# One pool of eight PSUM banks, whole folded transposes and new orders in a ViT tower kernel

## Chip, cores and metric

The kernel runs as one program on all 8 cores of a Trainium2 chip. Each core works on 4 of the 32 images and no core talks to another. The metric is the device time in microseconds (us) of the slowest core; lower is better.

## What is computed

```python
h = patches @ W + b                        # 32 images, 441 tokens of 768 numbers, E = 256
x = layernorm(h)
adj = 32 nearest tokens of each token      # d2 = |x|^2 + |y|^2 - 2 x.y, diagonal excluded, top_k
q, k, v = split(x @ Wqkv)                  # 8 heads of 64
attn = softmax(where(adj, q @ k.T * 64**-0.5, -inf))
h = h + (attn @ v) @ Wout + bout
x = layernorm(h)                           # then a slice attention (64 slices for each head)
w = softmax((x @ W_x + b_x) @ W_slice + b_slice) / temp)
tok = w.T @ (x @ W_fx + b_fx) / (w.sum + 1e-5)
out = softmax(tok W_q (tok W_k).T * scale) @ (tok W_v)
h = h + (w @ out) @ W_out + b_out
```

## The kernel before

All large products are split: an operand is held as an fp16 high part and an fp16 low part, and a product is high x high, high x low and low x high, summed in PSUM. A core's 441 tokens are three tiles of 128 and a tail of 57 (held as 64).

Work of one image, in order: `tok` (patches to tokens), `turn_z` (transposes of the normalised tokens), `norms` and `gram` (distances), 4 rounds of MAX8 and MATCH_REPLACE8 on VectorE for the neighbours of each tile, a mask, `qk` and `vals`, then 14 steps of attention, then `pv` (4 pairs of heads), `proj`, `turn_z2`, `logits`, `fxs`, `tokens`, the small slice attention (`token_tr`, `token_q`, `token_scores`, `attn_tr`, `blend`, `mixes`) and `outputs`. The stages of two or three images are woven into each other.

A step `(i, s)` of attention covers one pair of heads (X and Y) and one tile of tokens. TensorE writes two banks of scores (`scores`, L841, L842). VectorE adds the mask and takes the row minimum (L2099) and frees the banks. ScalarE takes the exponential with its sum (`exps`, L1474), VectorE the reciprocal (L2107), GpSimd and ScalarE scale X and Y (L2833, L1482). ScalarE writes the high parts (`high_parts`, L1491), GpSimd the low parts (`low_parts`, L2845), into one of two `parts` buffers. SyncE then issues a transposing DMA for the high parts (`turn_high`) and one for the low (`turn_low`) into `probsT`, from which `pv` reads (L904, L908; L865, L872 for the last image). In the first three images, steps 3 and 10 are folded: the 64-wide tail tokens of an even pair of heads and of the following odd pair lie in the two halves of the partitions. There `turn_part` issues two DMAs for each of high and low, one for each half (L454), four in a folded step; every other step takes two (L451; L449 in the last image, whose layout is another).

Each engine runs a list of such functions, written out by hand in one order; an engine works strictly down its list, waits on semaphores, and a function that waits holds up all behind it. SyncE's list also holds the loads of patches (`load`, L413), the transposes of slice weights (`turn_sw`, L477, L480) and the stores.

PSUM has eight banks in three fixed groups. `front` is a ring of two banks, for `tok`, `zT`, `x2`, `gram`, `q`, `k` and `v`; `rest` is a ring of two, for `pv`, `proj`, `z2T`, `logit`, `fx` and all that follows; four `scores` banks go two by two to even and odd steps. In a ring the n-th product takes bank n mod 2, and TensorE waits ahead of it until the product two before it has been read out:

```python
def before(self, kind, img, k):
    n = self.at[kind, img, k] - len(self.banks)
    return self.slots[n] if n >= 0 else None
```

Most products are read out twice: ScalarE takes the high part (L1450 for q), then VectorE subtracts it from the bank to get the low part (L1977), and only then is the bank free. A `scores` step `s` waits until VectorE has read step `s - 2`. `keep_warm` (L696) puts products of 512 columns whose result nobody reads on TensorE, in 12 places of its list, 43 in all.

Of the kernel before, what the change touches and what calls it, by code (L numbers as in the profile page):

```python
# [11 lines left out]
E = 256  # L12
# [96 lines left out]
class Ring:  # L109

    def __init__(self, banks, sems, slots, fills):
        self.banks, self.slots, self.sems, self.fills = banks, slots, sems, fills
        self.at = {slot: n for n, slot in enumerate(slots)}
        self.per = {kind: sum(1 for s in slots if s[0] == kind and s[1] == 0) for kind, _, _ in slots}

    def bank(self, kind, img, k):
        return self.banks[self.at[kind, img, k] % len(self.banks)]
# [23 lines left out]
FRONT_SLOTS = [  # L143
    ("tok", 0, 0), ("tok", 0, 1), ("tok", 0, 2), ("tok", 0, 3), ("zT", 0, 0), ("tok", 1, 0), ("zT", 0, 1),
# [36 lines left out]
def build(nc, xt, wtok, btok, wqkv, wout, bout, wfx, bfx, wxT, bx, wslice, bslice, temp,  # L181
# [5 lines left out]
    with ctx:  # L187
# [173 lines left out]
        def turned_count(i, s):  # L361

            n = sum(1 + (j < LAST and step_place(j, r)[1] is None)
                    for j in range(i + 1) for r in range(STEPS if j < i else s + 1) if r % 2 == s % 2)
            return 16 * n
# [9 lines left out]
        def cols_of(t):  # L375
            return slice(t * P, (t + 1) * P)
# [2746 lines left out]
```

## Time and profile before

| | us |
|---|---|
| median of 2 runs | 389.07 (388.19 to 389.95) |
| the profiled execution, its own time | 389.1 |
| its span, slowest core (core 2) | 387.3 |
| its span, fastest core (core 6) | 379.4 |
| TensorE busy, core 2 | 348.0 |
| VectorE busy | 298.3 |
| ScalarE busy | 284.8 |
| GpSimd busy | 269.4 |

The span is that of one core, from its first to its last instruction; the time of an execution is that of the slowest core and what lies around it, 1.8 us here. Busy time of TensorE holds the tail of each product's pipeline, so that even a product that is followed closely by the next seems to last longer than the pitch at which they start.

### The profile page before, as it was taken

To read this page: it belongs to the slowest core of one execution; us is meant where nothing else is said; L and a number is where in the kernel's file an instruction comes from. 1 tells how busy PE (TensorE), PEld (TensorE's weight loads), DVE (VectorE), ACT (ScalarE), POOL (GpSimd) and SP (SyncE) were. 2 spreads that over 40 slices of the span, in tenths; PEclk is the share of its full clock that TensorE was granted. 3 is DMA by queue.
4 is the path that set the end of the run, shared out by engine and by line. 5 is a ranking of instruction groups with operands and counts; after the bars stand their busy time and mean duration, and the time that the engine had idled before them with its cause. 6 is when DMAs were issued, how large, how long until landed. Compare 5 with 4: busy or idle time off the path is not lost.

```text
span 387.3 us, 9378 instructions; the slowest of 8 cores (379.4 to 387.3 us)
## 1 busy us (share of the span) xinstructions
PE 348.0 (90%) x3063; PEld 216.5 (56%) x3063; DVE 298.3 (77%) x844; ACT 284.8 (74%) x634; POOL 269.4 (70%) x354
## 2 busy tenths in 40 slices
PE   8679898798689999998969999999998999798885
PEld 3454774343257764645738765666664664655654
DVE  1266999799998989998947969999899966536432
ACT  4272569989999998887848789898899988344140
POOL 5576777978768797986546898696879997056200
PEclk9698999999999999999989999999999999899999
DMA  7994202898657356448683525958687389500501
GB/s 178 233 305 143 62 3 52 157 144 173 114 115 154 75 97 135 91 91 138 141 132 73 96 51 100 145 77 132 105 157 121 74 151 149 85 0 2 125 19 47
DMA packets 137056, 43.03 MB, mean 111 GB/s; under 512 B 123340, under 2 KB 135344, under 8 KB 137008
## 3 DMA queue, kind: packets, MB, share of 16 engines
q1 hardware_dynamic: 136576, 41.65, 56.1%
q10 hardware_dynamic: 432, 0.79, 0.9%
q8 instruction: 25, 0.41, 0.5%
q14 instruction: 23, 0.19, 0.2%
HBM read 11.25 MB, written 1.81 MB: 34 GB/s over the span
## 4 chain that ended last, share of the span: by engine, by line
PE 56%; DMA 10%; DVE 8%; ACT 7%; SPq 6%; issue 6%; POOL 6%; DVEq 0%; ACTq 0%; POOLq 0%
PE front L724 8%; DMA probsT<-parts 8%; PE rest L659 5%; PE rest L661 5%; PE rest L660 5%; PE rest L904 5%; PE scores L841 4%; PE front L659 4%; POOL parts L2845 4%; PE front L660 3%; PE front L661 3%; SPq L454 3%; SPq L449 3%; ACT probs L1474 2%; DMA patches<-xt 2%
## 5 line engine op out<-in xcount | busy, mean ns | idle before, releaser
L2845 POOL TENSOR_TENSOR parts<-probs,parts 128x441 f16<-128x441 f32 x112 | 113.1, 1034 | 23.5 <-DMA probsT<-parts 12.1
L1474 ACT ACTIVATE probs<-probs,nmx 128x441 f32<-128x441 f32 x112 | 72.9, 655 | 3.8 <-DVE nmx L2099 3.7
L2099 DVE CUSTOM_DVE_ANT_0 probs<-scores,mask 128x441 f32<-128x441 f32 x112 | 64.1, 612 | 3.8 <-ACT mask L1435 1.3
L1491 ACT ACTIVATE parts<-probs 128x441 f16<-128x441 f32 x112 | 57.5, 566 | 1.8 <-DMA probsT<-parts 1.8
L2833 POOL TENSOR_SCALAR probs<-probs,rec 128x441 f32<-128x441 f32 x56 | 35.7, 640 | 22.1 <-DVE rec L2107 18.5
L2068 DVE MATCH_REPLACE8 score<-top,score 128x441 f32<-128x441 f32 x64 | 38.3, 603 | 0.1
L2066 DVE MAX8 top<-score 128x8 f32<-128x441 f32 x64 | 37.8, 609 | 0.4
L1482 ACT ACTIVATE probs<-probs,rec 128x441 f32<-128x441 f32 x56 | 36.5, 656 | 0.9 <-DVE rec L2107 0.8
L724 PE MATMUL front<-wtok_h,patches_h 128*128 128x256 f16 (+1 forms) x120 | 27.8, 286 | 5.1 <-POOL patches_l L2785 1.9
L724 PE MATMUL front<-wtok_l,patches_h 128*128 128x256 f16 (+1 forms) x120 | 27.6, 284 | 0.0
L724 PE MATMUL front<-wtok_h,patches_l 128*128 128x256 f16 (+1 forms) x120 | 27.6, 284 | 0.0
L659 PE MATMUL front<-zT_h,wqkv_h 128*128 128x441 f16 x64 | 22.5, 352 | 5.0 <-DVE q_l L1977 4.0
L2785 POOL TENSOR_TENSOR patches_l<-patches,patches_h 128x768 f16<-128x768 f32 (+1 forms) x13 | 20.2, 1550 | 5.5 <-ACT patches_h L1395 5.5
L904 PE MATMUL rest<-probsT,v_h 128*64 128x441 f16 x144 | 18.9, 369 | 5.3 <-DMA probsT<-parts 4.0
L661 PE MATMUL front<-zT_h,wqkv_l 128*128 128x441 f16 x64 | 22.4, 350 | 0.0
L660 PE MATMUL front<-zT_l,wqkv_h 128*128 128x441 f16 x64 | 22.4, 350 | 0.0
L1474 ACT ACTIVATION_READ_ACCUMULATOR probs<-probs,nmx 128x1 f32 x112 | 21.4, 191 | 0.0
L659 PE MATMUL rest<-wout_h,oT_h 128*128 128x256 f16 x64 | 18.1, 283 | 0.4 <-DVE oT_l L1977 0.2
L1499 ACT ACTIVATE oT_h<-rest 128x441 f16<-128x441 f32 (+2 forms) x16 | 8.6, 537 | 13.0 <-PE rest L908 8.4
L661 PE MATMUL rest<-wout_h,oT_l 128*128 128x256 f16 x64 | 18.0, 282 | 0.0
L660 PE MATMUL rest<-wout_l,oT_h 128*128 128x256 f16 x64 | 18.0, 282 | 0.0
L1977 DVE TENSOR_TENSOR oT_l<-rest,oT_h 128x441 f16<-128x441 f32 (+2 forms) x16 | 9.9, 616 | 9.4 <-ACT oT_h L1499 9.4
(316 smaller groups left out, 1146.7 us busy)
## 6 DMA issues: line engine op xcount, KB each, us to landing
patches<-xt SPq DMA_DIRECT2D x10, 384.0 KB, 4.5
probsT<-parts SPq DMA_TRANSPOSE x124, 3.1
out<-h SPq DMA_DIRECT2D x3, 384.0 KB
probsT<-wqkv SPq DMA_DIRECT2D x1, 1024.0 KB, 9.0
patches<-xt SPq DMA_DIRECT2D x3, 192.0 KB, 4.6
probsT<-wqkv SPq DMA_DIRECT2D x1, 512.0 KB, 9.2
probsT<-wfx SPq DMA_DIRECT2D x1, 512.0 KB, 8.1
probsT<-wxT SPq DMA_DIRECT2D x1, 512.0 KB, 8.8
```

Of the source, the lines that this page charges most:

```text
L659: mm(out_, lhs[0], rhs[0], start=first, stop=False)
L660: mm(out_, lhs[0], rhs[1], start=False, stop=False)
L661: return mm(out_, lhs[1], rhs[0], start=False, stop=last)
L724: last = mm(bank_[r, 0:E], x, w[:, k, :], start=(k == n == 0), stop=(k == KT - 1 and n == 2))
L904: mm(bank_[own, 0:TOKENS], head_values(v_, m, p, j), probsT[:, p % 2, x, WHOLE[j] + m, 0:TOKENS], start=(n == m == 0), stop=False)
L1474: A_(probs[probs_place(i, s)][:, j, :], probs[probs_place(i, s)][:, j, :], ACT.Exp, scale=-1.0, bias=nmx[:, n:n + 1], accum_out=den[:, n:n ...
L1482: A_(own, own, ACT.Copy, scale=rec[:, n:n + 1]).then_inc(odd_scaled, 1)
L1491: A_(parts[s % 2][:, 0, j * NP:j * NP + TOKENS], probs[probs_place(i, s)][:, j, :], ACT.Copy).then_inc(part_high, 1)
L2066: V.max(out=top8[:, t, :], in_=tile).then_inc(knn_step[t], 1)
L2068: V.match_replace(out=tile, in_to_replace=top8[:, t, :], in_values=tile, imm_value=TAKEN)\
L2099: V.tensor_tensor_reduce(out=probs[probs_place(i, s)][:, j, :], in0=score_banks[2 * (s % 2) + j][:, 0:TOKENS], in1=mask[i % 2][:, t, 0:TOK ...
L2845: G_.tensor_tensor(parts[s % 2][:, 1, own], probs[probs_place(i, s)][:, j, :], parts[s % 2][:, 0, own], ALU.subtract)\
```

## The change

1. In the first three images `probsT` has one row of 896 columns for each block: the even pair's tiles and tail in columns 0 to 447, then the odd pair's tail in 448 to 511 and its tiles from 512. The two tails lie side by side, so that a folded step is turned by one DMA of 128 partitions for the high parts and one for the low. `pv` of an odd pair reads 448 columns in place of 441, and `proj` looks for the tail ahead of the tiles.
2. The three groups of banks become one pool of eight. A list `SLOTS` gives each product its bank by number, scores (X, Y) and the products of the setup included. Ahead of a product TensorE waits for whoever had that bank last.
3. `high_parts(i, s)` waits in addition until `low_parts(i, s - 2)` is done.
4. The lists of all five engines are put in another order. 43 `keep_warm` products stay, in other places: 19 stood behind `tokens(3)` and 13 do after the change; 10 stand between `turn_z2(2, 0)` and `proj(3, 0)`, where none stood.

```diff
-class Ring:
+class Banks:
     def __init__(self, banks, sems, slots, fills):
+        self.home = {slot[:3]: slot[3] for slot in slots}
+        for kind, img, k, n in slots:
+            self.last[kind, img, k] = newest.get(n)
+            newest[n] = (kind, img, k)
     def before(self, kind, img, k):
-        n = self.at[kind, img, k] - len(self.banks)
-        return self.slots[n] if n >= 0 else None
+        return self.last[kind, img, k]
+SLOTS = [
+    ("tok", 0, 0, 0), ("tok", 0, 1, 1), ("tok", 0, 2, 2), ("tok", 0, 3, 3), ("zT", 0, 0, 4), ("tok", 1, 0, 5),
...
+    ("gram", 1, 2, 2), ("X", 0, 9, 3), ("Y", 0, 9, 1), ("pv", 0, 0, 2), ("q", 1, 0, 6), ("X", 0, 10, 4),
+    ("Y", 0, 10, 5), ("X", 0, 11, 3), ("Y", 0, 11, 1), ("gram", 1, 3, 7), ("pv", 0, 1, 4), ("X", 0, 12, 5),
+    ("Y", 0, 12, 6), ("q", 1, 1, 3), ("q", 1, 2, 1), ("k", 1, 1, 7), ("X", 0, 13, 5), ("Y", 0, 13, 6), ("v", 1, 0, 5),
...
+    ("q", 2, 3, 2), ("X", 2, 3, 6), ("Y", 2, 3, 0), ("out", 0, 0, 3), ("out", 0, 1, 5), ("out", 0, 2, 3),
+    ("out", 0, 3, 2), ("pv", 1, 3, 5), ("X", 2, 4, 3), ("Y", 2, 4, 2), ("X", 2, 5, 7), ("Y", 2, 5, 4), ("v", 2, 1, 6),
...
-        probsT = sb("probsT", [P, 2, 2, BLOCKS, NP], fp16)
+        probsT = sb("probsT", [P, 2, BLOCKS, 2 * NP], fp16)
...
             def turn_part(i, s, x, done):
                 elif p is not None:
-                    sp.dma_start_transpose(probsT[:, p % 2, x, :, cols_of(t)], src).then_inc(done, 16)
+                    at = p % 2 * WIDE + t * P
+                    sp.dma_start_transpose(probsT[:, x, :, at:at + P], src).then_inc(done, 16)
                 else:
-                    for f, r in enumerate(FOLDS):
-                        sp.dma_start_transpose(probsT[:, f, x, :, TAIL0:NP], src[r, :]).then_inc(done, 16)
+                    sp.dma_start_transpose(probsT[:, x, :, TAIL0:WIDE], src).then_inc(done, 16)
...
             def scores(i, s):
-                if i * STEPS + s > 1:
-                    pe.wait_ge(scores_free, i * TILES + 2 * (s - 1))
-                X, Y = score_banks[2 * (s % 2):2 * (s % 2) + 2]
+                X, Y = [empty(front, kind, i, s) for kind in "XY"]
...
             def high_parts(i, s):
                     act.wait_ge(turned[s % 2], turned_count(*((i, s - 2) if s >= 2 else (i - 1, s + STEPS - 2))))
+                    act.wait_ge(part_low, i * TILES + 2 * s - 2)
```

Of the orders, TensorE's around the end of the first image's attention and SyncE's around the load of tile 2 of image 3:

```diff
             scores(0, 12)
-            scores(0, 13)
-            qk(1, "k", 1)
+            qk(1, "q", 1)
             qk(1, "q", 2)
+            qk(1, "k", 1)
+            scores(0, 13)
+            vals(1, 0)
+            tok(2, 0)
+            qk(1, "k", 2)
             scores(1, 0)
             qk(1, "q", 3)
             scores(1, 1)
-            qk(1, "k", 2)
             pv(0, 2)
-            vals(1, 0)
-            tok(2, 0)
             pv(0, 3)
...
             turn_high(1, 8)
+            turn_sw(0, 1)
             turn_low(1, 8)
+            load(3, 2)
+            turn_high(1, 9)
...
             turn_high(1, 13)
-            load(3, 2)
             turn_low(1, 13)
```

## Rows read from the trace of the kernel before

**Rows 1.** The page: busy time of each engine, core 2.

```profile
PE 348.0 (90%) x3063; PEld 216.5 (56%) x3063; DVE 298.3 (77%) x844; ACT 284.8 (74%) x634; POOL 269.4 (70%) x354
```

**Rows 2.** Busy time by stretch: stretch, length, PE, PEld, DVE, ACT, POOL, granted clock, DMA share, GB/s.

```profile
60.00:113.00 53.00, 43.76 (x325) 20.94 (x325) 48.06 (x145) 50.87 (x123) 42.19 (x50) 1.00 0.76 138
113.00:178.00 65.00, 63.33 (x544) 37.78 (x544) 59.76 (x176) 57.55 (x131) 54.02 (x71) 1.00 0.53 101
178.00:200.00 22.00, 18.38 (x150) 12.71 (x152) 17.37 (x50) 15.94 (x36) 13.12 (x13) 0.93 0.81 146
200.00:265.00 65.00, 64.67 (x555) 41.76 (x552) 55.30 (x160) 55.48 (x128) 51.56 (x69) 1.00 0.55 95
265.00:300.00 35.00, 32.95 (x294) 20.71 (x292) 32.98 (x98) 32.47 (x75) 27.39 (x35) 1.00 0.77 130
300.00:336.00 36.00, 31.46 (x496) 21.04 (x492) 25.70 (x76) 28.66 (x67) 26.63 (x36) 1.00 0.74 123
```

**Rows 3.** TensorE's waits, 60 to 110: us in total, times, longest.

```profile
PE front L659 <- DVE q_l L1977: 4.0, 3, 2.0
PE front L659 <- DVE v_l L1977: 1.5, 3, 0.8
PE front L746 <- DVE zT_l L1977: 1.4, 1, 1.4
```

**Rows 4.** SyncE's queue in order of time: start, us, line, count.

```profile
97.74 5.45 SPq L454 DMA_TRANSPOSE probsT<-parts  x4
103.28 8.11 SPq L451 DMA_TRANSPOSE probsT<-parts  x6
```

**Rows 5.** Transposing DMAs: ns on SyncE's queue, then us to landing; L454, then L451.

```profile
L454 SPq DMA_TRANSPOSE probsT<-parts x24: 1188/1258/1653, 73.6 to 260.6; - x24
...
DMA to landing us min/median/max: 2.5/2.7/4.4
...
L451 SPq DMA_TRANSPOSE probsT<-parts x72: 1220/1250/2036, 63.6 to 270.0; - x72
...
DMA to landing us min/median/max: 2.9/3.1/6.8
```

**Rows 6.** Stretches of halves (first) and of whole transposes, columns as in rows 2.

```profile
97.70:103.30 5.60, 3.75 (x24) 1.46 (x24) 5.60 (x17) 5.59 (x14) 4.39 (x6) 1.00 0.56 106
...
262.00:270.00 8.00, 7.92 (x62) 4.88 (x62) 7.39 (x21) 7.00 (x15) 5.07 (x7) 1.00 0.92 145
```

**Rows 7.** TensorE in order of time: `pv(1, 2)` and `pv(1, 3)`, core 2.

```profile
178.41 0.75 PE L904 MATMUL rest<-probsT,v_h 128*64 128x441 f16 x6 [1.17 <-issue]
...
197.23 1.32 PE L904 MATMUL rest<-probsT,v_h 128*64 128x441 f16 x6 [3.12 <-DMA probsT<-parts]
```

**Rows 8.** The same `pv(1, 3)` on core 6.

```profile
192.16 0.75 PE L904 MATMUL rest<-probsT,v_h 128*64 128x441 f16 x6 [1.98 <-DVE h L2228]
```

**Rows 9.** SyncE's queue: the folded step (1, 10), and the load of tile 2 of image 3.

```profile
169.90 5.13 SPq L454 DMA_TRANSPOSE probsT<-parts  x4
...
188.75 0.55 SPq L413 DMA_DIRECT2D patches<-xt  x1
```

**Rows 10.** The chain that ended last: start, us, what.

```profile
190.10 6.77 DMA probsT<-parts
```

**Rows 11.** TensorE's waits for turned probabilities, 280 to 336.

```profile
PE rest L865 <- DMA probsT<-parts: 3.5, 3, 1.7
```

**Rows 12.** Span and granted clock of two cores.

```profile
core 2: 387.3 us, clock 0.978
...
core 6: 379.4 us, clock 1.000
```

**Rows 13.** The tail of TensorE's list: `keep_warm`, `values(3, 1)` and `outputs(3, 0)`.

```profile
370.43 1.24 PE L696 MATMUL front<-wtok_h,ones_fx 128*128 128x512 f16 x5
372.60 1.10 PE L1022 MATMUL rest<-wvo_s,z2f_or_tokens 128*128 128x256 f32 x4 [0.92 <-ACT probsT L1577]
...
378.48 0.27 PE L659 MATMUL rest<-z2T_or_mix_h,swT 128*128 128x256 f16 x1 [0.60 <-DVE z2T_or_mix_l L1977]
```

More of the change, by code:

```diff
@@ L313, in build @@
         T4, C4 = range(NT), range(PAIRS)
-        front = Ring([bank(f"front{n}") for n in range(2)], full_and_free(FRONT_KINDS), FRONT_SLOTS, {"v": 2, "tok": 2})
-        rest = Ring([bank(f"rest{n}") for n in range(2)], full_and_free(REST_KINDS), REST_SLOTS,
-                    {"pv": 2, "logit": 2, "fx": 2, "out": 2})
-        score_banks = [bank(f"scores{n}") for n in range(4)]
-        setup_banks = score_banks[2:]
+        banks = [bank(f"bank{n}") for n in range(8)]
+        scores_full = [sem(f"scores_full{j}") for j in "XY"]
+        scores_free = sem("scores_free")
+        logit_weights, wlog_high = sem("logit_weights"), sem("wlog_high")
+        bank_sems = full_and_free(FRONT_KINDS + REST_KINDS)
+        for j, kind in enumerate("XY"):
+            bank_sems[kind] = (scores_full[j], scores_free)
+        for kind, free in (("wlog", logit_weights), ("blog", logit_weights), ("wqk", wlog_high), ("wvo", wlog_high)):
+            bank_sems[kind] = (None, free)
+        front = rest = Banks(banks, bank_sems, SLOTS, {"v": 2, "tok": 2, "pv": 2, "logit": 2, "fx": 2, "out": 2})
         early_in = [sem(f"early_in{n}") for n in range(2)]
@@ L361, in turned_count, with token_cols @@
         def turned_count(i, s):
-            n = sum(1 + (j < LAST and step_place(j, r)[1] is None)
-                    for j in range(i + 1) for r in range(STEPS if j < i else s + 1) if r % 2 == s % 2)
-            return 16 * n
+            return 16 * sum(1 for j in range(i + 1) for r in range(STEPS if j < i else s + 1) if r % 2 == s % 2)
+        def token_cols(p):
+            return slice(0, TOKENS) if p % 2 == 0 else slice(NP, 2 * NP)
         def out_place(i, k, oT):
@@ L521, in _ @@
             turn_low(0, 7)
-            load(2, 2)
             turn_high(0, 8)
@@ L696, in keep_warm, with keep_warm_for @@
                     mm(bank_[:, :], ones_fx[:], wtok_h[:, 0:2, :], start=True, stop=True)
-            def keep_warm_for(n, ring_, kind, i, k):
-                slot = ring_.before(kind, i, k)
-                if slot is not None:
-                    pe.wait_ge(*ring_.gone(*slot))
-                    take_wait()
-                keep_warm(n, ring_.bank(kind, i, k))
-            def keep_warm_last(n):
-                pe.wait_ge(*front.gone(*FRONT_SLOTS[-2]))
-                take_wait()
-                keep_warm(n, front.bank(*FRONT_SLOTS[-2]))
+            def keep_warm_for(n, kind, i, k):
+                keep_warm(n, empty(front, kind, i, k))
             def tok(i, t):
@@ L900, in pv @@
                     return
+                cols = token_cols(p)
+                dst = slice(0, cols.stop - cols.start)
                 for n, (v_, x) in enumerate(products):
@@ L907, in pv @@
                     for own in FOLDS:
-                        last = mm(bank_[own, 0:TOKENS], v_[own, NT - 1, p * DH:(p + 1) * DH],
-                                  probsT[own, p % 2, x, SHARED, 0:TOKENS], start=False, stop=(n == len(products) - 1))
+                        last = mm(bank_[own, dst], v_[own, NT - 1, p * DH:(p + 1) * DH],
+                                  probsT[own, x, SHARED, cols], start=False, stop=(n == len(products) - 1))
                         if n == len(products) - 1:
@@ L921, in proj @@
                 for p in C4:
-                    own = slice(p * NP + t * P, p * NP + (t + 1) * P)
+                    at = p * NP + t * P
+                    if i < LAST and p % 2 == 1:
+                        at = p * NP + HALF + t * P if t < NT - 1 else p * NP
+                    own = slice(at, at + P)
                     last = split_product(bank_[:, 0:E], (oT_flat[0][:, own], oT_flat[1][:, own]),
@@ L1197, in _ @@
             scores(2, 5)
+            vals(2, 1)
             proj(1, 0)
             proj(1, 1)
-            vals(2, 1)
             proj(1, 2)
+            tok(3, 0)
             proj(1, 3)
-            tok(3, 0)
             turn_z2(1, 0)
@@ L1382, in setup_products_out @@
                 act.wait_ge(setup_products, 1)
[L1383 removed]
+                A_(wqk_s[:], front.bank("wqk", 0, 0)[:, 0:P], ACT.Copy)
                 for g in range(2):
[L1385 removed]
+                    A_(wvo_s[:, 2 * g:2 * g + 2, :], rest.bank("wvo", 0, g)[:, :].rearrange("p (c e) -> p c e", c=2), ACT.Copy)
                 act.wait_ge(logit_weights, 1)
```

1275 lines of the change are left out of this document (633 added, 642 removed), and 44 rows, old and new, of tables (FRONT_SLOTS, SLOTS).

## Prediction

> **What bounds the kernel now.** I read the busy times first [rows 1]. TensorE has 348.0 us of work in a span of 387.3, VectorE 298.3, ScalarE 284.8, GpSimd 269.4, so at the whole kernel's scale TensorE is the tightest. The table by stretch says where that holds [rows 2]. From 113 to 178 TensorE is busy for 63.33 of 65 us and from 200 to 265 for 64.67 of 65: there nothing but less work on TensorE, or the same work begun earlier, can help. The holes are elsewhere: 9.2 us from 60 to 113 (53.00 less 43.76), 3.6 us from 178 to 200, 2.1 us from 265 to 300 and 4.5 us from 300 to 336. A hole ahead of a packed stretch is worth its own length, because all TensorE work behind it moves up, if the other engines can follow. From 60 to 113 that is in question: ScalarE is busy for 50.87 of 53 us, VectorE for 48.06.
>
> Next come the waits of TensorE in the first hole [rows 3]. Three groups, 4.0 + 1.5 + 1.4 = 6.9 us, end when VectorE has read a low part out of a `front` bank (q_l, v_l, zT_l). That is the ring of two: the next `qk` or `norms` has its data and waits for a bank. The third look is at `pv`, since it ends a unit of attention: `pv(1, 2)` starts after 1.17 us of idle time and `pv(1, 3)` after 3.12 us, which the trace puts on turned probabilities [rows 7]. On core 6 the same `pv(1, 3)` waits 1.98 us, and there for VectorE's `h`, which is the reading of an `out` bank two places before it in the `rest` ring [rows 8]. So about 2 us of it is a bank and the rest is the DMA. Last, SyncE's queue.
>
> **The folded step.** Of 4 DMAs two go, in steps 3 and 10 of three images: 6 x 2 = 12 fewer, 112 `probsT` transposes in place of 124. A half takes 1258 ns on SyncE's queue, a whole one 1250 [rows 5]: the queue pays by the instruction, not by the size. Four halves hold it for 5.45 us and six whole ones for 8.11, so a folded step should fall to about 2.7 us and free 2.7 [rows 4]; over six steps 16 us of SyncE, which is not the bound on average. What the path gets is the part that someone waits for. Step (1, 10) is issued from 169.90 for 5.13 us [rows 9]. Its fourth DMA starts near 173.8 (three quarters on); with the longest landing of a half, 4.4 us [rows 5], that is 178.2, and `pv(1, 2)`, which needs it, starts at 178.41. Two DMAs would be in by 169.90 + 1.25 + 3.1 = 174.3, before TensorE comes to `pv(1, 2)` at 177.2. The 1.17 us go. Next late is VectorE's or ScalarE's reading, not this DMA. In the first image the fold of step 10 starts at 97.74 and later steps queue right behind it [rows 4]; there a gain reaches `pv(0, 3)`, but only if ScalarE, at 96%, makes the parts sooner. I take nothing for it; bounds 0 to 2.7 us.
>
> The transfer itself does not shrink. While four halves pass, the DMA share is 0.56; while whole ones pass back to back, 0.92 [rows 6]. A half is about half a load, and the bytes stay. The Trainium skill (DMA: Bandwidth & Descriptors, Rules for kernel authors) says that transfers to disjoint partition halves serialise and that one of 128 partitions is better. Read as if each half cost a whole transfer's engine time, this would free DMA time as well and bring up to 1 us more at `pv(1, 3)`, for a sum 1 us lower than mine; the share of 0.56 speaks against that reading, and the queue's rows agree with the advice.
>
> The odd pairs' `pv` reads 448 columns for 441: 1.6% more. Six of its 24 products take 0.75 us at full clock [rows 7], so all take at most 3.0; 1.6% of that, six times, is 0.3 us.
>
> **The pool.** Of the 6.9 us of waits for `front` banks, the pool can take all, since in TensorE's list no `pv` stands before the tenth score step and the `rest` banks hold no product of use until then. It can also take none: a product still has to be read by ScalarE and VectorE, and these two do not get faster. With six places to store in rather than two, TensorE can run ahead through the burst and pay it back in the packed stretches, where ScalarE has 7.5 us to spare in 65 and VectorE 5.2 [rows 2]. I take half, 3.4 us; bounds 0 and 6.9. The `pv(1, 3)` wait of 1.98 us loses its ring neighbour (its bank was last used by `out(0, 1)`, one `outputs` earlier): I take 1.5, bounds 0 and 1.98.
>
> **New waits.** Before, a score step waited only for the score step two back. After, 42 of 56 steps have at least one of X and Y in a bank last used by another kind of product (counted in `SLOTS`), which ScalarE and VectorE must have read. Most of these lie five or more places back. Close are `X(1, 6)` behind `proj(0, 2)` (3 places), `X(2, 4)` and `Y(2, 4)` behind `out(0, 2)` and `out(0, 3)` (3). The trace has no such wait on scores; the nearest are the ring's, two places back, 2.0 us at the longest [rows 3], and the bound from below is 0. I take 0.3 us for each of the three, 1 us. The added wait of `high_parts` on `low_parts` of two steps before sits at the head of ScalarE's queue, with exponentials and read-outs behind it. GpSimd already did that low part before it scaled the present step wherever it ran one step ahead; now it may run further ahead. I take 0; at worst one low part of about 2 us in a few steps.
>
> **Orders.** On SyncE's queue `load(3, 2)` leaves its place between the parts of step (1, 13) for one before step (1, 9). Issued at 188.75 [rows 9], it was followed by a transposition that took 6.77 us [rows 10] where the median is 3.1. The wait that this adds on core 2, 3.12 less 1.98, or 1.1 us, goes. Moved past the loads and transposes of slice weights, it now shares the engines with (1, 9), whose landing nobody awaits for another four steps; if that cover is gone, 3.7 us come back. `vals(1, 0)` and `tok(2, 0)` come ahead of `scores(1, 0)`: work that needs no probabilities fills the first hole, counted above, at the price of later scores. In the last image ten `keep_warm` products (five take 1.24 us in all [rows 13], so 0.25 each at most) stand where none stood, 2.5 us if TensorE is not idle there; it waits 3.5 us for turned probabilities in that part [rows 11], so I take them as hidden, and that wait as unchanged. In the tail six such products less: `values(3, 1)` and `outputs(3, 0)` wait 0.92 and 0.60 us beside them [rows 13], so they cost nothing and give nothing.
>
> **The sum.** Gains 1.2 (fold) + 3.4 (`front` banks) + 1.5 (`pv(1, 3)`, bank) + 1.1 (load) = 7.2; losses 1.0 (new waits) + 0.3 (columns) = 1.3. Of the remaining 5.9 I let 5.1 pass, since the last image's steps are paced by VectorE (32.98 of 35 us) and ScalarE (32.47 of 35) [rows 2]. 389.1 less 5.1 is 384.0. The profiled execution, 389.1, is the median of the runs, 389.07.
>
> **Rivals.** *Nothing passes.* ScalarE's 96% in the first hole is the bound, TensorE's stored products are paid back in the same hole, only 1 to 2 us remain: 388. For it: [rows 2]. Against it: the next stretch is bound by TensorE. *All passes*: 6.9 + 2.0 + 1.2 + 1.1, and 2.7 in the first image, less 1.3: 12.6 us, 376.5. Half to two thirds of that is already over 2%. *Scores are held up* (the slower side). The place is `empty(front, "X", i, s)`. When ScalarE and VectorE lag, the pool lets `outputs`, `proj` and `qk` results sit in the banks that scores need, and VectorE, which would have had score rows to do, starves. The price is the ring's longest wait, 2.0 us [rows 3], for each step met. Against 6 us of gains it decides from three or four steps on; with eight of the 42, 16 us are lost and 6 won: 399. Against it: the order of `SLOTS` leaves most of them five or more places. *The clock.* The span runs from 379.4 on core 6, granted 1.000, to 387.3 on core 2, granted 0.978 [rows 12]; from 178 to 200, around the 3.12 us wait, core 2 was granted 0.93 [rows 2], so part of it ran at 1.2 GHz. Closing that hole can give 1 to 2 us more on the slowest core, new holes as much less. The skill (TensorE: Matmul & The Clock Gate, A second HAM failure mode) warns that cycling products through PSUM banks makes small holes after which the clock falls. By it the new pool would lose what it wins, 389; in 60 to 113 the trace disagrees, with 6.9 us of bank waits at a granted clock of 1.00.
>
> **How the numbers follow.** The forecast (382 to 387) has a chance of 0.40; nothing passes, the clock included (387 to 392), 0.24; all or most passes (below 382) 0.25; scores are held up (above 392) 0.11. 2% is 7.8 us, about what a measurement of this kernel can tell: below 381.3 or above 396.9. Hence 0.24, 0.69 and 0.07. The range leaves 0.1 at each end: 376 to 393.
>
> **What would show it.** Right: L454 gone, SyncE 2.7 us for a folded step, waits of L659 on q_l and v_l between 60 and 110 under 3.5 us, `pv(1, 2)` without idle time, TensorE's packed stretch beginning some 4 us earlier. Wrong: waits of L841 or of L2099 on TensorE's scores, VectorE idle for more than 10% between 113 and 265, or a last image whose steps take as long from start to end and begin no earlier.

## The result and the profile after

| us | median | runs |
|---|---|---|
| before | 387.29 (385.60 to 392.63) | 10 |
| after | 373.55 (371.77 to 374.83) | 11 |
| ratio | 0.9637, 95% interval 0.9611 to 0.9663 | |

The change gains 13.7 us. The forecast was 384.0, range 376 to 393: too slow, and the time lies below the range. The nearest case was the rival "all passes" (376.5, chance 0.25). The profiled execution of after took 371.57 us, with a span of 369.6 (core 4). Disturbed executions are left out throughout; of e3 and e15 only two others remain, so they stand without an interval.

Busy time of the slowest core (core 4) of the changed kernel, against [rows 1]:

```profile
PE 339.0 (92%) x3063; PEld 216.1 (58%) x3063; DVE 298.6 (81%) x844; ACT 283.5 (77%) x634; POOL 266.6 (72%) x354
```

TensorE's busy time fell by 9.0 us with the same 3063 products, the others' by 3 at most. Part of the 9.0 is the clock: a mean of 0.978 over 387.3 us [rows 12] is some 17 us at the lower of the two levels, 0.991 over 369.6 some 7, and 10 us less of it are an estimated 5 us less of busy time. Spans and clocks of the changed kernel, against [rows 12]; all eight lie between 364.8 and 369.6 us and 0.984 and 0.995:

```profile
core 2: 368.3 us, clock 0.986
...
core 4: 369.6 us, clock 0.991
...
core 6: 365.7 us, clock 0.995
```

Busy time by stretch of the changed kernel, core 4, cut at the same work as [rows 2] (columns as there), and the tail:

```profile
60.00:110.00 50.00, 42.59 (x301) 20.79 (x303) 44.75 (x137) 46.21 (x111) 38.21 (x44) 0.97 0.91 140
110.00:174.00 64.00, 62.70 (x550) 38.40 (x548) 60.21 (x175) 58.59 (x137) 51.06 (x71) 1.00 0.71 112
174.00:193.00 19.00, 18.35 (x166) 12.51 (x164) 17.41 (x51) 14.19 (x32) 14.14 (x13) 1.00 0.75 132
193.00:258.00 65.00, 64.95 (x554) 42.23 (x552) 57.32 (x164) 58.16 (x134) 57.02 (x74) 1.00 0.61 104
258.00:290.00 32.00, 31.62 (x349) 21.13 (x346) 30.45 (x94) 30.05 (x72) 24.30 (x34) 1.00 0.71 130
290.00:326.00 36.00, 32.92 (x504) 22.07 (x502) 25.82 (x77) 29.00 (x68) 27.21 (x36) 1.00 0.79 120
326.00:369.60 43.60, 35.92 (x291) 25.53 (x289) 20.37 (x51) 13.78 (x27) 13.34 (x16) 1.00 0.22 43
```

The holes of TensorE are 7.4, 1.3, 0.7, 0.1, 0.4 and 3.1 us where they were 9.2, 1.7, 3.6, 0.3, 2.1 and 4.5 [rows 2]. The tail is 43.6 us long where it was 51 in the kernel before, core 2:

```profile
336.00:387.00 51.00, 42.34 (x388) 28.79 (x380) 20.97 (x52) 14.57 (x28) 14.48 (x18) 0.97 0.16 37
```

Its clock was 0.97 there, so up to 1.5 of these 7.4 us are that core's clock (0.03 x 51) and not the change.

So the first hole, the one that the forecast lived on, shrank by less than 2 us; the places behind 178 and the end did the rest.

To see where the time came from, I take the start of some of TensorE's products as milestones: the median over the eight cores, the variant less before. The execution of before started its setup 1.3 us later than that of e1 and 1.4 later than that of the changed kernel, so 1.3 of each number below is not the change. Each column is one execution. From `setup()` to `pv(0, 3)` six kernels that do the same work there as the changed one (after, e5, e6, e7, e8, e14) need 72.2 to 73.9 us, and three that do the same as before (before, e11, e12) 74.7 to 75.5. Differences of under 1.7 us in this part are therefore within what one execution can tell. From `scores(3, 0)` to `outputs(3, 3)` the changed kernel, e8 and e14 agree within 0.4 us.

| start of | before, us | e1 fold | e2 pool | e3 both | e4 all but fold | after |
|---|---|---|---|---|---|---|
| scores(0, 0) | 48.91 | -1.31 | -1.78 | -2.06 | -1.94 | -1.62 |
| scores(0, 5) | 68.24 | -1.31 | -4.33 | -4.62 | -2.53 | -2.21 |
| scores(0, 7) | 75.48 | -1.31 | -0.47 | -0.72 | -3.40 | -3.15 |
| pv(0, 3) | 111.64 | -2.87 | -0.62 | -1.30 | -1.74 | -2.51 |
| tokens(0, 0) | 159.76 | -2.83 | -0.92 | -1.78 | -3.14 | -4.15 |
| pv(1, 2) | 176.79 | -4.22 | -1.10 | -2.90 | -2.91 | -4.67 |
| pv(1, 3) | 194.06 | -4.27 | -1.74 | -3.59 | -4.88 | -6.29 |
| scores(3, 0) | 251.93 | -4.28 | -1.49 | -3.61 | -4.89 | -6.29 |
| pv(3, 1) | 302.47 | -4.27 | -2.38 | -4.86 | -6.69 | -8.19 |
| pv(3, 3) | 330.86 | -4.65 | -2.74 | -5.27 | -8.05 | -9.63 |
| turn_z2(3, 1) | 340.44 | -5.26 | -2.89 | -6.08 | -8.85 | -10.43 |
| tokens(3, 0) | 355.96 | -5.26 | -3.67 | -6.86 | -12.28 | -13.86 |
| outputs(3, 3) | 376.96 | -5.26 | -3.84 | -7.03 | -12.54 | -14.13 |

Up to `pv(1, 3)` the change brought 6.3 less 1.3, so 5.0 us, where the forecast had 5.9. Behind `scores(3, 0)` it brought 7.8 us, where the forecast had nothing: 4.1 up to `turn_z2(3, 1)` and 3.7 behind it.

SyncE's queue in a folded step of the changed kernel, then the folded transposes (L490) alone, against [rows 4, 5]:

```profile
95.69 2.58 SPq L490 DMA_TRANSPOSE probsT<-parts  x2
...
L490 SPq DMA_TRANSPOSE probsT<-parts x12: 1222/1293/2139, 69.3 to 249.1; - x12
...
DMA to landing us min/median/max: 3.0/3.8/5.5
...
L488 SPq DMA_TRANSPOSE probsT<-parts x72: 1220/1250/3067, 57.1 to 259.0; - x72
...
DMA to landing us min/median/max: 2.9/3.1/7.1
```

2.58 us for 5.45; in step (1, 10) it is 3.56 for 5.13. The median landing is 3.8 us where a half took 2.7 [rows 5]. Size is not all of that: the whole transposes of the other steps (L488), of 128 partitions too, land in 3.1, and the quickest in 2.9 to 3.0 against 2.5 for a half. So about 0.4 us belong to the size; why the folded ones land later than the others is open.

`pv(1, 2)` and `pv(1, 3)` in the changed kernel, TensorE of core 4, against [rows 7, 8]:

```profile
173.57 0.75 PE L926 MATMUL bank<-probsT,v_h 128*64 128x441 f16 x6 [0.61 <-DVE k_l L2003]
...
189.69 0.76 PE L926 MATMUL bank<-probsT,v_h 128*64 128x448 f16 x6 [0.65 <-DMA probsT<-parts]
```

TensorE's waits in the changed kernel, core 4, first from 60 to 110 (against [rows 3]), then from 258 to 326 (against [rows 11]):

```profile
PE bank L695 <- DVE nmx L2125: 2.8, 2, 2.4
PE bank L868 <- DVE v_l L2003: 2.7, 1, 2.7
PE bank L868 <- DVE nmx L2125: 1.1, 1, 1.1
...
PE bank L885 <- DMA probsT<-parts: 1.2, 1, 1.2
PE bank L1008 <- DVE token L2214: 1.2, 1, 1.2
```

The 6.9 us on q_l, v_l and zT_l [rows 3] are gone by name, and 6.6 us stand in their place: `qk` and `vals` now wait for score rows, and a score for a v (L868 writes the scores of a folded step). The 3.5 us that the forecast called unchanged [rows 11] are 1.2.

### The profile page after: what moved, and what is told of

Same layout as the page of the kernel before. It is cut to its first block, busy times and chain, and to the rows that moved or that the text cites. A ratio compares the mean times of both kernels' runs of the same rounds, so it can differ in the third digit from the quotient of the medians.

```text
span 369.6 us, 9426 instructions; the slowest of 8 cores (364.8 to 369.6 us)
## 1 busy us (share of the span) xinstructions
PE 339.0 (92%) x3063; PEld 216.1 (58%) x3063; DVE 298.6 (81%) x844; ACT 283.5 (77%) x634; POOL 266.6 (72%) x354
## 4 chain that ended last, share of the span: by engine, by line
PE 52%; DVE 12%; DMA 10%; issue 8%; POOL 7%; SPq 4%; ACT 4%; DVEq 0%; ACTq 0%; POOLq 0%
PE bank L695 9%; PE bank L697 8%; PE bank L696 8%; DMA probsT<-parts 6%; PE bank L752 5%; PE bank L861 4%; POOL parts L2871 4%; DMA bout_s<-bout 3%; PE bank L926 2%; DVE score L2094 2%; SPq L488 2%; DVE top L2092 2%; PE bank L1061 1%; DMA v_l<-wtok 1%; PE bank L885 1%
## 5 line engine op out<-in xcount | busy, mean ns | idle before, releaser
L2125 DVE CUSTOM_DVE_ANT_0 probs<-bank,mask 128x441 f32<-128x441 f32 x112 | 64.0, 611 | 5.4 <-POOL parts L2871 3.0
L752 PE MATMUL bank<-wtok_h,patches_h 128*128 128x256 f16 (+1 forms) x120 | 26.6, 276 | 3.0 <-POOL patches_l L2811 1.9
L752 PE MATMUL bank<-wtok_h,patches_l 128*128 128x256 f16 (+1 forms) x120 | 26.4, 274 | 0.0
L752 PE MATMUL bank<-wtok_l,patches_h 128*128 128x256 f16 (+1 forms) x120 | 26.4, 274 | 0.0
L695 PE MATMUL bank<-zT_h,wqkv_h 128*128 128x441 f16 x64 | 22.5, 351 | 0.8 <-DVE zT_l L2003 0.5
L697 PE MATMUL bank<-zT_h,wqkv_l 128*128 128x441 f16 x64 | 22.4, 350 | 0.0
L696 PE MATMUL bank<-zT_l,wqkv_h 128*128 128x441 f16 x64 | 22.4, 350 | 0.0
L926 PE MATMUL bank<-probsT,v_h 128*64 128x441 f16 (+1 forms) x144 | 17.9, 354 | 2.8 <-DVE score L2079 0.8
L695 PE MATMUL bank<-wout_h,oT_h 128*128 128x256 f16 x64 | 17.5, 273 | 0.6 <-DVE oT_l L2003 0.6
L697 PE MATMUL bank<-wout_h,oT_l 128*128 128x256 f16 x64 | 17.4, 272 | 0.0
## 6 DMA issues: line engine op xcount, KB each, us to landing
patches<-xt SPq DMA_DIRECT2D x10, 384.0 KB, 5.0
out<-h SPq DMA_DIRECT2D x3, 384.0 KB
```

Source lines behind the costliest of these rows:

```text
L695: mm(out_, lhs[0], rhs[0], start=first, stop=False)
L696: mm(out_, lhs[0], rhs[1], start=False, stop=False)
L697: return mm(out_, lhs[1], rhs[0], start=False, stop=last)
L752: last = mm(bank_[r, 0:E], x, w[:, k, :], start=(k == n == 0), stop=(k == KT - 1 and n == 2))
L2125: V.tensor_tensor_reduce(out=probs[probs_place(i, s)][:, j, :], in0=front.bank("XY"[j], i, s)[:, 0:TOKENS], in1=mask[i % 2][:, t, 0:TOKENS ...
```

## Experiments

Gains are against the kernel before on the same chip. Milestones are as in the table above.

**e1, the fold alone** (orders and groups of banks of before; new layout and whole folded DMAs). e1 to e4 all hold the new layout and the added wait of `high_parts` (item 3 of the change); neither was run by itself.

```diff
-                    for f, r in enumerate(FOLDS):
-                        sp.dma_start_transpose(probsT[:, f, x, :, TAIL0:NP], src[r, :]).then_inc(done, 16)
+                    sp.dma_start_transpose(probsT[:, x, :, TAIL0:WIDE], src).then_inc(done, 16)
```

> The folded step's two DMAs alone (side-by-side layout, 448 columns for odd pairs), with the orders and the three bank groups of before. Before is 387.3 us, after 373.6. If the queue time of the fold is on the path at pv(1, 2) and behind the first image's fold (my forecast), 1 to 3 us go: 384.5 to 386.5. If the gain of the whole change lies in the bank pool or in the orders, this one stays within 1 us of before. If the whole DMA time of two transfers went as well, 5 us or more would go.

380.22 us against 386.03, ratio 0.9867 (0.981 to 0.9924). Two steps carry it: 1.6 us at `pv(0, 3)` (from -1.31 to -2.87) and 1.4 at `pv(1, 2)`; 1.0 follows behind `pv(3, 1)`. The second had been forecast at 1.2, the first at nothing. Counted from `setup()`, e1 needs 73.2 us to `pv(0, 3)`, 1.5 to 2.3 less than the three kernels with the work of before.

**e2, the pool alone** (orders of before, four DMAs, each bank the one longest free in the trace of before).

```diff
-        n = self.at[kind, img, k] - len(self.banks)
-        return self.slots[n] if n >= 0 else None
+        return self.last[kind, img, k]
```

> The pool alone: the orders of before, four DMAs in a folded step, and each product given the one of eight banks that had been read out longest at that moment in the trace of before. Theory A (the waits of TensorE for a bank are the gain, about 10.6 us of them between 50 and 110 us, 9 us in small pieces behind): 374 to 380. Theory B (my forecast's sizes: half of the first hole and pv(1, 3), 5 us): 381 to 384. Theory C (a pool is of no use without orders that run ahead; ScalarE and VectorE bound it): 385 to 388.

381.55 us against 386.03, ratio 0.9897 (0.9834 to 0.9959). TensorE's waits from 60 to 112 in this kernel, core 4:

```profile
PE bank L864 <- DVE k_l L2006: 3.5, 2, 2.2
PE bank L929 <- DMA probsT<-parts: 1.7, 1, 1.7
PE bank L777 <- POOL score L2847: 1.4, 1, 1.4
```

With the 1.3 us taken off, TensorE was 3.0 us ahead by `scores(0, 5)` and 0.8 behind by `scores(0, 7)`: it ran ahead, and then scores waited for k_l. At `pv(0, 3)` it is 0.7 behind. The pool's gain lies in image 3 and the tail: 2.3 us from `scores(3, 0)` on.

The waits are only half of that loss. The other half is TensorE's clock, core 4 of this kernel and below it core 4 of before:

```profile
60.00:65.70 5.70, 3.74 (x28) 1.68 (x27) 4.34 (x14) 5.61 (x15) 3.82 (x5) 1.00 0.87 162
65.70:72.50 6.80, 5.45 (x17) 2.26 (x14) 5.26 (x17) 6.80 (x18) 6.23 (x9) 0.50 0.86 159
```

```profile
60.00:75.00 15.00, 11.67 (x74) 5.44 (x73) 11.74 (x36) 14.91 (x38) 12.46 (x16) 1.00 0.83 136
```

TensorE, busy without a gap from 50 to 60, then idled for 2.0 of 5.7 us, and for the next 6.8 us it was granted half of full speed, 1.2 GHz. This is no matter of one core: from 60 to 75 all eight cores of before and of e1 were granted 1.00, all eight of e2 and of e3 0.77 to 0.89. From `scores(0, 5)` to `scores(0, 7)` e2 takes 11.15 us for 7.24. It idles for 3.3 us in place of 1.5, and it is busy at the lower clock for 4.2 us, which is an estimated 2.1 us lost. The sum, 1.9 + 2.1, is the 3.9 us. From `setup()` to `pv(0, 3)` it is busy at the lower clock for 7.9 us (before: none, the changed kernel: 3.1), up to 4 us lost, more than what it lacks there. Whether the longer holes or the other banks of the `keep_warm` products brought the clock down was not tried.

**e3, pool and fold, orders of before.** The edits of e1 and e2 together.

> Pool and folded DMAs, orders of before. If the parts add, this is the sum of the two single gains. What is missing to 373.6 is what the new orders give (theory C: 8 us or more; theory A: 4 or less).

Two runs, 378.68 and 379.31 us. The end comes 7.0 us early by the milestones, the 1.3 included. e1 and e2 with their common 1.3 counted once give 3.95 + 2.5 + 1.3 = 7.8, so the two nearly add.

**e4, the change without the fold's DMAs** (four for a folded step, all else as after).

```diff
-                    sp.dma_start_transpose(probsT[:, x, :, TAIL0:WIDE], src).then_inc(done, 16)
+                    for f, r in enumerate(FOLDS):
+                        sp.dma_start_transpose(probsT[:, x, :, TAIL0 + f * HALF:TAIL0 + (f + 1) * HALF], src[r, :])\
+                          .then_inc(done, 16)
```

> The kernel after, but each folded step turned by four DMAs of 64 partitions again (same layout). If the two whole DMAs bring what my forecast said, 1 to 3 us are lost: 374.5 to 376.5. If the new orders rest on the shorter fold, more is lost than the fold alone gave in the orders of before: 377 or more. If SyncE's queue is not on the path, 373.6.

375.15 us against 386.03, ratio 0.9731 (0.9674 to 0.9788). Beside the changed kernel the fold is worth 1.6 us by the milestones. By the ratios of two chips it would be 0.0094, or 3.6 us, but two chips differ by 0.008 with one kernel (e8 and e14 below).

**e5, late orders of before** (the changed kernel up to `gram(3, 0)`, from there all five lists as before).

**e6, tail orders of before** (the same, but only behind step (3, 13); it holds 53 `keep_warm` products in place of 43). Of TensorE's list in e6:

```diff
             blend(2)
-            fxs(3, 1)
+            keep_warm_for(2, "z2T", 3, 1)
             turn_z2(3, 1)
+            fxs(3, 1)
...
             logits(3, 2)
-            logits(3, 3)
             fxs(3, 2)
             fxs(3, 3)
+            logits(3, 3)
```

**e7, GpSimd's tail order of before**, all else as after:

```diff
-            slice_weights(3, 0)
...
+            slice_weights(3, 0)
+            bias_h2(2)
+            bias_h2(3)
...
-            bias_h2(2)
...
-            bias_h2(3)
```

**e8, before's 19 keep_warm products in the tail**, all else as after.

> The kernel after, but from gram(3, 0) on (about 225 us) all five lists run in the order of before; pool and folded DMAs stay. The trace shows 7.5 us of the 14 gained behind that point. If they come from the new orders, 377 to 381. If they come from the pool alone, 374 to 376. If it is only what the front part passes on, 373.6.

> The kernel after with the orders of before only behind the last attention step (3, 13). Between turn_z2(3, 1) and tokens(3, 0) the change won 3.4 us. If the order of the tail is the cause, 375.5 to 378; if the pool is (banks that tokens, logits and outputs no longer wait for), 373 to 374.5.

> The kernel after, but GpSimd alone runs its tail in the order of before: root2(3, 1) ahead of slice_weights(3, 0), and both bias_h2 (about 2.35 us each) ahead of slice_weights(3, 1). If GpSimd's order is what sped the tail up, 375.5 to 378, as much as the whole tail; if it had cover, 373 to 374.5.

> The kernel after with the keep_warm products of before behind tokens(3): 19 in their old places in place of 13. My forecast called the six fewer free: 373 to 374. If they stood on the tail's path, 0.25 us each, 374.5 to 375. If the clock falls without them at times, this one is faster than after, 372 to 373.

| | median | ratio to before (389.48) | interval | start of tokens(3, 0) against after |
|---|---|---|---|---|
| e5 | 378.12 | 0.9713 | 0.9645 to 0.9781 | +5.05 |
| e6 | 375.55 | 0.9641 | 0.958 to 0.9703 | +3.64 |
| e7 | 375.00 | 0.9632 | 0.9553 to 0.971 | +2.81 |
| e8 | 372.01 | 0.9542 | 0.9474 to 0.9611 | -0.86 |

e8 is as fast as the changed kernel where both ran on one chip (e13, e14), so it is the measure of this chip: the late orders are worth 6.1 us, those of the tail 3.5, GpSimd's alone 3.0. From `turn_z2(3, 1)` to `tokens(3, 0)` alone e6 loses 2.6 and e7 1.9 us. The row that shows it is TensorE's only wait of size from 326 to 348 in e7, core 4; the changed kernel has none there:

```profile
PE bank L695 <- POOL sw_hl L2893: 1.8, 1, 1.8
```

GpSimd's tail in the changed kernel, core 4: start, us, line, what.

```profile
336.07 1.15 POOL L2893 TENSOR_TENSOR sw_hl<-sw,sw_hl 128x512 f16<-128x512 f32 x1 [0.60 <-ACT sw_hl L1562]
337.18 2.37 POOL L2878 TENSOR_TENSOR h<-h,bout_s 128x1024 f32<-128x1024 f32 x1
...
341.92 1.78 POOL L2893 TENSOR_TENSOR sw_hl<-sw,sw_hl 128x512 f16<-128x512 f32 x2
343.67 2.35 POOL L2878 TENSOR_TENSOR hX<-hX,bout_s 128x1024 f32<-128x1024 f32 x1
```

The same stretch in the kernel before, core 4:

```profile
340.75 1.04 POOL L2860 TENSOR_TENSOR sw<-sw,lrec 128x512 f32<-128x512 f32 x1
341.75 2.36 POOL L2852 TENSOR_TENSOR h<-h,bout_s 128x1024 f32<-128x1024 f32 x1
344.08 2.34 POOL L2852 TENSOR_TENSOR hX<-hX,bout_s 128x1024 f32<-128x1024 f32 x1
...
355.37 1.78 POOL L2867 TENSOR_TENSOR sw_hl<-sw,sw_hl 128x512 f16<-128x512 f32 x2
```

Two additions of 2.35 us, which only the final `outputs` need, stood ahead of the last slice weights, which `tokens(3)` needs. The last pair of `sw_hl` is done at 343.7 where it was 357.2.

**e9 and e10, ScalarE relieved** in the first image, in the kernel before and in the changed one.

```diff
-                own = probs[probs_place(i, s)][:, 1, :]
+                own = probs[probs_place(i, s)][:, 1, :] if i > 0 else probs[probs_place(i, s)][:, 1, 0:1]
```

> The kernel before, but ScalarE's scaling of the odd head (scale_odd, L1482) is done on one column in place of 441 in the first image, so that the odd heads' probabilities of that image stay unscaled. That takes some 14 x 0.45 = 6 us of ScalarE's work out of the stretch from 60 to 113. Theory S (ScalarE, busy for 96%, sets the pace of the first hole): pv(0, 3) comes 3 us or more earlier, with the same two-bank rings. Theory B (the two-bank rings set it): pv(0, 3) moves by under 1 us.

> The same relief in the kernel after, with the first image's odd heads unscaled. Theory S: pv(0, 3) 3 us or more earlier than in after. Theory B: with the pool the banks no longer hold TensorE up, so ScalarE matters only here: 3 us or more earlier here and nothing in the kernel before. If both move by less than 1 us, VectorE or the transposing DMAs set the pace.

e9: ratio 0.9969 (0.992 to 1.0017), no gain. `pv(0, 3)` starts 1.8 us later, counted from `setup()`. Its stretch and its waits from 60 to 112, core 4:

```profile
60.00:112.00 52.00, 43.64 (x313) 20.59 (x312) 45.83 (x138) 45.60 (x119) 39.51 (x46) 0.97 0.88 140
```

```profile
PE front L659 <- DVE q_l L1977: 3.2, 2, 2.4
PE front L746 <- DVE zT_l L1977: 1.5, 1, 1.5
PE front L659 <- DVE v_l L1977: 1.0, 2, 0.8
```

ScalarE falls to 88% and the ring's waits stay at 5.7 us. The clock of 0.97, where this core of before had 1.00, can hide 1.6 us at most (0.03 x 52). e10: 371.55 us against 387.65, ratio 0.9558 (0.9465 to 0.9652) with two runs; `pv(0, 3)` starts 0.6 us earlier than in the changed kernel, which is within the spread named above, and `values(3, 1)` 0.3. ScalarE's 96% [rows 2] was not the bound of the first hole.

**e11, GpSimd's new tail order in the kernel before** (the diff of e7 the other way round).

> The kernel before with GpSimd's tail alone in the order of after (both bias_h2 behind the slice weights they stood ahead of). In after, undoing this cost 1.9 us between turn_z2(3, 1) and tokens(3, 0). If GpSimd's order acts by itself, the same stretch shortens by 1.5 to 2.5 us: 385 to 386 beside 387.3. If it needs the pool, because TensorE waits for banks there in before, it shortens by less than 0.7 us.

386.99 us against 387.65, ratio 0.9956 (0.992 to 0.9992): 1.7 us by the ratio, 0.7 by the medians. By the milestones nothing: from `turn_z2(3, 1)` to `tokens(3, 0)` it takes 15.5 us, as before. TensorE's waits from 336 to 358 in this kernel, core 4:

```profile
PE rest L735 <- ACT zf L1508: 0.7, 1, 0.7
PE rest L785 <- DVE fx_l L1977: 0.5, 1, 0.5
```

No wait for slice weights here. TensorE itself comes late: its `logits(3, 3)` stands behind two `fxs` and waits for their bank in the ring of two. So in the rings the order of GpSimd is worth nothing. What it needs seems to be the pool, and not the new order of TensorE: with the pool and all orders of before TensorE already waits for the slice weights ahead of `tokens(3, 0)`. In e3, core 4, from 330 to 360:

```profile
PE bank L695 <- POOL sw_hl L2893: 1.4, 1, 1.4
```

e2 and e5 have the same wait of 1.4 us. GpSimd's new order in e2 or e3 was not run, so what it gives there, 1.4 us at most, is not shown. The new tail orders with the old rings were not tried: VectorE now reads `logits(3, 3)` ahead of fx(3, 0), whose bank the ring needs before TensorE can write `logits(3, 3)`, so the lists would wait in a circle. That much of the tail needs the pool.

**e12, only the load moved, in the kernel before.**

```diff
             turn_high(1, 13)
-            load(3, 2)
             turn_low(1, 13)
+            load(3, 2)
```

> The kernel before with load(3, 2) one place later on SyncE's queue, behind both transposes of step (1, 13) in place of between them (to stand before step (1, 9), as in after, it would need GpSimd's order too). If the load's traffic delays the last transposition that pv(1, 3) waits for, that one lands in 3.5 us or less in place of 6.8 and pv(1, 3)'s idle time falls from 2.0 to 3.1 us to under 2.0. If the bank two places before is what counts, pv(1, 3) stays where it was on most cores.

387.84 us in one run against 387.65: nothing that can be told in the time. But `pv(1, 3)` starts 1.8 us earlier, counted from `pv(1, 2)`; 0.8 of that is given back by the end. Core 6 of this kernel, TensorE at `pv(1, 3)`, the queue, and VectorE's `h`:

```profile
194.24 0.76 PE L904 MATMUL rest<-probsT,v_h 128*64 128x441 f16 x6
```

```profile
184.83 6.81 SPq L451 DMA_TRANSPOSE probsT<-parts  x3
191.73 0.55 SPq L413 DMA_DIRECT2D patches<-xt  x1
```

```profile
195.92 0.43 DVE L2228 SCALAR_TENSOR_TENSOR h<-rest,h 64x256 f32<-64x256 f32 x1
```

There is no idle time ahead of it, on cores 2 and 4 neither. The ring is that of before, and `pv(1, 3)` starts 1.7 us before the `h` of L2228 on which [rows 8] put its wait. It does not need that `h`: L2228 reads the tail tile, `out(0, 3)`, and in the ring of two `pv(1, 3)` takes the bank of `out(0, 2)`. In the kernel before, core 6, VectorE had read that bank at 189.71 (two tiles, the second is `out(0, 2)`), when TensorE was still at `outputs(0, 3)`:

```profile
188.77 0.94 DVE L2231 SCALAR_TENSOR_TENSOR h<-rest,h 128x256 f32<-128x256 f32 x2
```

So the bank cost nothing there, and the 1.98 us were the DMA's as well: the last of the four transposes that this `pv` needs was issued at 186.17 and landed 5.6 us later, at 191.8, and `pv` started at 192.16. In e12 it was issued at 190.42 and landed 3.2 us later.

**e13 and e14, changed kernel and e8 on one chip.**

> The changed kernel once more, as the measure for the three kernels beside it on one chip. Expected: 0.9637 of the kernel before, within 0.955 to 0.968. If it comes out at 0.955, the step of 0.009 between the first measurement and the run with the old keep_warm products belongs to the chip, not to the kernel.

> The changed kernel with the 19 keep_warm products of before in its tail in place of 13. Theory N (keep_warm products are neutral, as the prediction held): within 0.3% of the changed kernel on the same chip. Theory G (they hold the clock up or let TensorE's queue start earlier, worth the 0.009 seen between two chips): 3.5 us faster than the changed kernel beside it. No idle time of TensorE was seen to differ by more than 0.1 us, so N is the likelier.

0.9632 (0.9603 to 0.9661) and 0.9622 (0.9595 to 0.965), medians 370.60 and 370.68. The keep_warm products of the tail are neutral; the 0.009 belonged to the chips. No variant is measurably faster than the changed kernel.

**e15 and e16, VectorE relieved** in the changed kernel and in the one before.

```diff
-                tile = score[:, t, 0:TOKENS]
+                tile = score[:, t, 0:TOKENS if i != 1 else P]
```

> The changed kernel with the neighbour search of image 1 on 128 of its 441 columns: 32 rounds of MAX8 and MATCH_REPLACE8, which lie between 73 and 110 us, take about 0.2 us in place of 0.61, some 13 us less work for VectorE in that stretch; the neighbours of image 1 are thereby others. In the first hole of the changed kernel TensorE is idle for 11.8 us between 48 and 117 (core 4), and where it waits for a bank seven of the eight hold products that nobody has read. Theory R (the readers' pace fills the pool): with VectorE relieved pv(0, 3) starts at least 2 us earlier and the kernel gains 2 us or more, as the idle time falls to 9 or less. Theory D (turned probabilities and the chain of one step through all engines set the pace): idle time stays above 11, gain under 1 us.

> The same relief of VectorE in the kernel before. Theory R with its ring of two: the waits of qk for q_l and v_l shorten, since VectorE comes to the low parts sooner; pv(0, 3) 1 to 3 us earlier, gain 1 to 3 us. If the ring itself were the limit whatever the readers do (theory B, on which the prediction took 3.4 us for the pool): these waits stay near 6.9 us and the gain is under 1 us. ScalarE's relief left them at 5.7 and moved pv(0, 3) by nothing.

e15: two runs, 371.42 and 372.44 us. VectorE's busy time from 60 to 110 falls from 44.75 to 37.41 us; `pv(0, 3)` starts 0.8 us earlier, counted from `setup()`, within the spread of kernels that do the same there. e16: ratio 1.0004 (0.9974 to 1.0033), `pv(0, 3)` 0.7 earlier, and of the ring's waits 5.8 us stay. What is left in that stretch may be the chain of one attention step. GpSimd's largest wait from 60 to 110 in the changed kernel, core 4:

```profile
POOL parts L2871 <- DMA probsT<-parts: 6.9, 7, 1.6
```

It waits seven times for one of the two `parts` buffers, which the DMA still reads, at a DMA share of 0.91. On the same core it is 5.2 us in five waits in before and 4.2 in three in e1. e1 had shortened just this queue, and of all single edits it alone moved `pv(0, 3)` forward by more than the spread. A third buffer was not tried, so this cause is supported, not shown.

## Why the prediction was wrong

**The step that failed: "of the remaining 5.9 I let 5.1 pass", the last image and the tail taken as they were.** The reason given was VectorE's 32.98 and ScalarE's 32.47 of 35 us [rows 2]. Those are the rows of one stretch, 265 to 300. They say nothing about the 87 us behind it, of whose last 51 VectorE is busy for 21. Of the 12.8 us of the milestones (14.1 less 1.3), 7.8 arise from `scores(3, 0)` on. In e2 the pool makes 2.3 of them, in e1 the fold 1.0, and e5 puts the orders at 5.1 at `tokens(3, 0)` (8.4 in all, for 7.8). Three statements of that step fell with it. The wait for turned probabilities, "unchanged", went from 3.5 to 1.2 us on the cores shown. "They cost nothing and give nothing" was right of the keep_warm products (e14) and was all that the forecast said of the tail. GpSimd's list in the tail had no term, and is worth 1.9 us up to `tokens(3, 0)` (e7).

**The fold.** The queue's 2.7 us (2.58, though 3.56 in step (1, 10)), 112 transposes, 1.2 us at `pv(1, 2)` (1.4 in e1) and the next late one being a reading of VectorE (k_l, 0.61) were right. "I take nothing for it" in the first image was wrong: 1.6 us in e1. The condition that it set, that ScalarE must make the parts sooner, was not needed: e1 has the gain with ScalarE as busy as ever, 49.60 us of 52 on core 4. The Trainium skill (DMA: Bandwidth & Descriptors, Rules for kernel authors) advises one transfer of 128 partitions over two disjoint halves, which serialise. The advice holds here, on SyncE's queue: 1.29 us for one, 2 x 1.26 for two.

**The pool in the first hole, 3.4 us.** Mis-sized. Alone it gave nothing by `pv(0, 3)` (e2), as the clock took up to 4 us of that stretch and scores waited for banks. With the new orders the changed kernel won 0.9 us from `scores(0, 0)` to `pv(0, 3)` and 1.6 more by `tokens(0, 0)`; of these 2.5 us e4 shows 1.2 without the fold. In the changed kernel, where TensorE waits longest (`scores(0, 3)`, 2.7 us, and `vals(1, 0)`, 2.4), seven of eight banks hold products that have not been read out: the store is full, and the time is paid back in the same hole, as the rival "nothing passes" had it. Its reason, ScalarE's 96%, does not hold: neither ScalarE (e10) nor VectorE (e15) is alone what empties the store slowly. Where a read-out stands in VectorE's list counts too. Of the seven ahead of `vals(1, 0)` one is `k(1, 0)`, written from 68.05, whose low part VectorE takes only at 99.15. Reading it sooner was not tried.

**pv(1, 3), 1.5 for the bank and 1.1 for the load.** The two were one: e12 takes both with the load alone, 1.8 us. The bank's part was read off the name of a releaser [rows 8], and that `h` reads another bank than the one that `pv(1, 3)` takes (e12). The sum, 2.6, was too high by 0.8. The pool alone shortens the way from `pv(1, 2)` to `pv(1, 3)` by 0.6 us (e2); by what is open.

**New waits of scores, 1.0 us.** None of the three named places idles. The loss sits where the prediction did not look: `scores(0, 3)` waits 2.7 us behind v, in a bank whose last product is eleven places back. So the distance in `SLOTS` was no guide. The rival "scores are held up" did happen, once, in the first image.

**Clock.** The slowest core went from 0.978 to 0.991 on the profiled executions, and behind 110 no stretch of core 4 is below 1.00. The rival on the clock said that new holes could cost as much as closed ones give, and in the first hole they did: from 60 to 75 all cores of before were granted 1.00, those of the pool with the old orders 0.77 to 0.89 (e2, e3), and six of the changed kernel's cores 0.89 to 0.91, cores 4 and 6 1.00. The Trainium skill (TensorE: Matmul & The Clock Gate, A second HAM failure mode) tells of a kernel whose cycling through PSUM banks leaves short idle times, and whose clock goes down and up again. e2 and e3 agree with it; the kernel before does not, with 6.9 us of bank waits at 1.00. For core 4 of the changed kernel, granted 0.97 from 60 to 110, at most 1.5 us of 50 hang on it. By the whole time the pool lost less than it won, 0.9897 (e2), and not all of its gain, as the rival had it.

**Range.** It reached to 376 because its best case, 12.6 us, was the sum of the waits up to `pv(1, 3)`. A bound made of the places looked at is no bound on the kernel.

## What to carry to other kernels

Give every stretch of the span a row in the sum, the tail first: there nothing hides a late step, and every engine's list counts, also one busy for a third of the time. A step is worth something only where somebody waits for it: GpSimd's new order was worth nothing in the rings, where TensorE came too late for it, and 1.9 us in the changed kernel, so a reordering can't be costed list by list. Before putting a wait down to a bank, look up in the list of banks whether the releaser that is named reads the bank in question. And when a product may run ahead, look at the granted clock of the stretch behind it: what TensorE saves early it can lose again in a hole.

## What the runs showed of the hardware

A folded transpose of 128 partitions takes 1.29 us on SyncE's queue and 3.8 us to landing, a half 1.26 and 2.7 [rows 5], a whole one of another step 1.25 and 3.1: halving the size saves nothing at the queue and about 0.4 us of landing. The transpose issued next behind a load of 384 KB landed after 5.6 us (core 6) and 6.8 us (core 2) [rows 10], for a median of 3.1 [rows 5]; on a path that waits for the last transpose that is 1.8 us (e12). From 60 to 75 TensorE was granted 1.00 on all cores with rings and 0.77 to 0.89 on all cores with the pool and the same orders; on core 4 of e2 the fall to 1.2 GHz came after 2.0 us of idle time in 5.7.
